# Batch steps shifted by half a step, with layer 1's sum over the dims on VectorE

**Profiler page.** How to read it: one execution, slowest core, us unless ns; L and a number is a source line. 1 busy time by engine, 2 the same in 40 slices (tenths; PEclk the granted TensorE clock), 3 DMA queues, 4 the chain that set the end, 5 groups by cost and what they waited for, 6 DMA issues and landing times.

```text
span 1161.6 us, 17395 instructions
## 1 busy us (share of the span) xinstructions
PE 1112.3 (96%) x6796; PEld 495.4 (43%) x6796; DVE 1097.6 (94%) x566; ACT 322.4 (28%) x525; POOL 944.7 (81%) x676
## 2 busy tenths in 40 slices
PE   1799999999999999999999999999999999999998
PEld 0333333334444443444444444444444444444556
DVE  0699999999999999999999999999999999999995
ACT  1022322232223232232223332322233232323222
POOL 7778888888888888888888888888888888885530
PEclk9999999999999999999999999999999999999999
DMA  3677567666556677556767755776765676766330
GB/s 107 233 254 243 170 196 234 229 229 219 159 199 219 226 228 248 166 174 209 243 213 244 218 174 181 224 234 218 247 197 165 192 239 220 237 211 197 124 73 1
DMA packets 117281, 232.12 MB, mean 200 GB/s; under 512 B 22304, under 2 KB 48048, under 8 KB 117200
## 3 DMA queue, kind: packets, MB, share of 16 engines
q1 hardware_dynamic: 64144, 160.97, 39.7%
q10 hardware_dynamic: 36672, 65.82, 19.5%
q0 software_dynamic: 16384, 4.23, 3.2%
HBM read 157.00 MB, written 8.40 MB: 142 GB/s over the span
## 4 chain that ended last, share of the span: by engine, by line
PE 78%; POOL 9%; DVE 5%; issue 3%; DMA 2%; SPq 1%; ACT 0%; ACTq 0%; POOLq 0%; DVEq 0%
PE acc L695 71%; DVE zv L462 5%; POOL zp L404 5%; POOL emb L390 4%; PE top_ps L823 2%; DMA rot<-x_rows 2%; PE acc L744 1%; PE top_ps L810 1%; PE top_ps L813 1%; SPq L334 1%; PE top_ps L768 1%; SPq L315 0%; DMA x_rows<-x0t 0%; PE top_ps L831 0%; POOL x_sum L415 0%
## 5 line engine op out<-in xcount | busy, mean ns | idle before, releaser
L462 DVE TENSOR_TENSOR zv<-x_ps,rot 128x2048 f32<-128x2048 f32 (+1 forms) x524 | 1077.9, 2132 | 35.7 <-DMA rot<-x_rows 20.9
L695 PE MATMUL acc<-zv,w_sb 128*64 128x512 f32 x3380 | 766.0, 593 | 4.6 <-DVE zv L462 3.8
L390 POOL DMA_INDIRECT emb<-tables,idx x512 | 488.2, 953 | 141.0 <-issue 131.3
L695 PEld LDWEIGHTS acc<-zv,w_sb 128*64 128x64 f32 x3380 | 275.8, 137 | 404.7 <-issue 335.4
L404 POOL TENSOR_TENSOR zp<-rot,x_rep 128x1024 f32<-128x1024 f32 x125 | 416.1, 3329 | 36.3 <-DMA x_rep<-x_sb 19.9
L528 ACT ACTIVATE x_ps<-x_rep 128x1024 f32<-128x1024 f32 x125 | 128.0, 1024 | 238.6 <-DVE zv L462 118.7
L695 PE MATMUL acc<-zp,w_sb 128*64 128x512 f32 x716 | 178.4, 594 | 7.8 <-POOL zp L404 7.8
L695 PE MATMUL acc<-zv,w 128*64 128x256 f32 x1024 | 120.2, 387 | 5.4 <-DVE zv L462 5.3
L695 PEld LDWEIGHTS acc<-zp,w_sb 128*64 128x64 f32 x716 | 54.8, 137 | 109.9 <-issue 81.3
L583 ACT ACTIVATE x_sb<-acc 128x256 f32<-128x256 f32 (+1 forms) x96 | 40.2, 453 | 200.4 <-PE acc L695 200.4
L695 PEld LDWEIGHTS acc<-zv,w 128*64 128x64 f32 x1024 | 71.2, 138 | 52.6 <-DVE zv L462 13.2
(11 more groups left out here) (54 smaller groups left out, 189.4 us busy)
## 6 DMA issues: line engine op xcount, KB each, us to landing
rot<-x_rows SPq DMA_DIRECT2D x256, 512.0 KB, 9.7
x_rep<-x_sb ACTq DMA_DIRECT2D x250, 256.0 KB, 4.1
quad<-x_rows SPq DMA_DIRECT2D x30, 512.0 KB, 3.8
emb<-tables,idx POOLq DMA_INDIRECT x512
x_rows<-x0t SPq DMA_DIRECT2D x248, 32.0 KB
w_sb<-w SPq DMA_DIRECT2D x2, 512.0 KB, 4.8
wt<-w_top SPq DMA_DIRECT2D x1, 512.0 KB, 6.6
wt<-w_top SPq DMA_DIRECT2D x1, 256.0 KB, 5.3
```

What stands on the lines that cost most here:

```text
L390: nc.gpsimd.indirect_dma_start(emb[s % EMBS][:, i, :], None, tables, bass.IndirectOffsetOnAxis(ap=idx[:, s, i:i + 1], axis=0)).then_inc(ga ...
L462: nc.vector.tensor_tensor(out=zv[:, n % RING, 0:tiles, :], in0=bass.AP(x_ps[slot(unit)], 0, [[STEP, P], [0, tiles], [1, STEP]]), in1=rot[s ...
L695: ins = nc.tensor.matmul(acc[bank][HID * ab:HID * ab + HID, 0:width], weights, z[:, ab * BANK + n * width:ab * BANK + (n + 1) * width], st ...
```

**Old kernel.**

| | before |
|---|---|
| time, median of 3 | 1162.87 us (1162.7 to 1163.0) |
| the profiled execution, its own time | 1163.36 us |
| its span in the trace | 1161.6 us |
| PE (TensorE matmul) busy | 1112.3 us, 96% |
| DVE (VectorE) busy | 1097.6 us, 94% |
| POOL (GpSimd) busy | 944.7 us, 81% |
| ACT (ScalarE) busy | 322.4 us, 28% |
| granted TensorE clock | full (9 of 9 tenths) in all 40 slices |

**Reference program.**

```python
e = stack([tbl_f[ids[:, f]] for f in range(32)], axis=1)        # (2048, 32, 16)
xk, outs = e, []
for W in (W0, W1, W2):                                          # W0 (32,32,64), W1 and W2 (32,64,64)
    xk = relu(einsum('bmd,bhd,mhk->bkd', e, xk, W))
    outs.append(sum(xk, axis=2))                                # over the 16 dims
h = concatenate([concatenate(outs, axis=1), dense_ctx], axis=1) # (2048, 208)
h = maximum(h @ W_top1 + b_top1, 0)                             # 512
h = maximum(h @ W_top2 + b_top2, 0)                             # 256
y = h @ W_top3                                                  # (2048, 1)
```

**Patch.** STEPS becomes 33: the first and the last step have 32 rows (512 columns) and the 31 between them 64. The 64 rows of steps 0 and 32 are those of the last half block; step 0 has its first 32 rows and step 32 the others. A block c below the last is now made of the steps 2c + 1 and 2c + 2. The start runs layers 0 and 1 and half of layer 2 of step 0 before layer 0 of step 1. VectorE's sum_dims is called for layer 1 too, one tensor_reduce per step, which reads x2_sb in its order of columns (16 apart for one row's dims), and TensorE folds layer 1's sums with one matmul where it had four. GpSimd keeps add_halves for layer 0 alone, with pieces of their own for the last block (add_last_halves, which waits for layer 0 of its step and adds the same two halves of that step). GpSimd makes 6 tiles in every step from 1 on, except in unit (1, 1, 0), which has none, and none in step 0. The columns of half steps are handled by slices that are left out here.

```diff
-STEPS = BATCH // STEP_B
-STEPS_PER_BLOCK = STEPS // BLOCKS
+STEPS = BATCH // STEP_B + 1
+STEPS_PER_BLOCK = BLOCK // STEP_B
 ...
+def places(s):
+    return ROWS_LO // 2 if s in (0, STEPS - 1) else ROWS_LO
+def first_place(s):
+    return ROWS_LO // 2 if s == STEPS - 1 else 0
+def run(s):
+    return DLOW * places(s)
+def half_columns(s):
+    return ROWS_HI * run(s)
+def part(s):
+    return (s + 1) % STEPS_PER_BLOCK
+def block_of(s):
+    return (s - 1) // STEPS_PER_BLOCK if s > 0 else BLOCKS - 1
+GATHER_ORDER = [(s, i) for s in range(STEPS) for i in range(places(s))]
 ...
-    order = [(0, 0), (0, 1), (1, 0)]
-    for t in range(STEPS):
+    order = [(0, 0), (1, 0), (0, 1), (2, 0), (0, 2), (1, 1)]
+    for t in range(1, STEPS):
 ...
-UNITS = [(layer, s, g) for layer, s in GROUPS for g in range(1 if layer == 0 else HALVES)]
-
-UNITS.insert(3, UNITS.pop(1))
-
-SELECTED = 5
+UNITS = [(0, 0, 0), (1, 0, 0), (1, 0, 1), (2, 0, 0), (0, 1, 0), (2, 0, 1), (1, 1, 0), (1, 1, 1), (0, 2, 0)]
+SPLIT = 7
+UNITS += [(layer, s, g) for layer, s in GROUPS[6:] for g in range(1 if layer == 0 else HALVES)]
+SELECTED = 7
 ...
-    return [1 - t % 2, 2] if layer == 0 else [t % 2]
+    if (layer, s) == (2, 0):
+        return [0]
+    return [t % 2, 2] if layer == 0 else [1 - t % 2]
 ...
-    if layer == 0 or (layer, s) == (1, 0) or (layer, s, g) == (1, 1, 0):
+    if layer == 0 or s == 0 or (layer, s, g) == (1, 1, 0):
         return []
-    if g == 1 or (layer == 2 and s % 4 == 3):
+    if g == 1:
 ...
-        xsum = [sb(f"x{n + 1}_sum", [P, STEPS_PER_BLOCK * ROWS_HI, RUN // 2]) for n in range(2)]
-        x3_sum = sb("x3_sum", [P, 2, STEPS_PER_BLOCK, STEP_B])
+        x1_sum = sb("x1_sum", [P, 2, STEPS_PER_BLOCK * ROWS_HI, RUN // 2])
+        x_sum = {n: sb(f"x{n + 1}_sum", [P, 3, STEPS_PER_BLOCK, STEP_B]) for n in (1, 2)}
 ...
-            def add_halves(layer, c):
-                pool.wait_ge(evacuated, GROUP[layer, 2 * c + 1] + 1)
+            def add_halves(c):
+                pool.wait_ge(evacuated, GROUP[0, 2 * c + 2] + 1)
                 if c > 0:
                     pool.wait_ge(top_written, TURN["fold01", c - 1] + 1)
                 pattern = [[STEPS_PER_BLOCK * BANK, P], [RUN, STEPS_PER_BLOCK * ROWS_HI], [1, RUN // 2]]
-                nc.gpsimd.tensor_tensor(out=xsum[layer][:, :, :], in0=bass.AP(xs[layer], 0, pattern),
-                                        in1=bass.AP(xs[layer], RUN // 2, pattern), op=ALU.add
-                                        ).then_inc(summed[layer], 1)
+                nc.gpsimd.tensor_tensor(out=x1_sum[:, 0, :, :], in0=bass.AP(xs[0], 0, pattern),
+                                        in1=bass.AP(xs[0], RUN // 2, pattern), op=ALU.add
+                                        ).then_inc(summed[0], 1)
+            def add_last_halves(s):
+                pool.wait_ge(evacuated, GROUP[0, s] + 1)
+                rows = [[STEPS_PER_BLOCK * BANK, P], [run(s), ROWS_HI], [places(s), DLOW // 2], [1, places(s)]]
+                out = x1_sum[:, 1, (s != STEPS - 2) * ROWS_HI:(s != STEPS - 2) * ROWS_HI + ROWS_HI, :]
+                nc.gpsimd.tensor_tensor(out=out.rearrange("p q (d b) -> p q d b", b=ROWS_LO)[:, :, :, first_place(s):
+                                                                                          first_place(s) + places(s)],
+                                        in0=bass.AP(xs[0], part(s) * BANK, rows),
+                                        in1=bass.AP(xs[0], part(s) * BANK + run(s) // 2, rows), op=ALU.add
+                                        ).then_inc(last_summed, 1)
+            def add_block(c):
+                if c < BLOCKS - 1:
+                    add_halves(c)
+                else:
+                    add_last_halves(STEPS - 2)
+                    add_last_halves(STEPS - 1)
 ...
-                if (layer, s, g) == (1, 1, 1):
-                    add_halves(0, 0)
-                if (layer, g) == (2, 1) and s % 2 == 1 and s + 1 < STEPS:
-                    add_halves(0, (s + 1) // 2)
-                if (layer, g) == (2, 0) and s % 2 == 0:
-                    add_halves(1, s // 2)
+                if (layer, s, g) == (1, 2, 1):
+                    add_block(0)
+                if (layer, g) == (2, 1) and s % 2 == 0 and s + 2 < STEPS:
+                    add_block(s // 2)
 ...
-            def sum_dims(s):
-
-                c = s // STEPS_PER_BLOCK
-                dve.wait_ge(evacuated, GROUP[2, s] + 1)
-                if c > 1:
-                    dve.wait_ge(top_written, TURN["fold2", c // 2 - 1] + 1)
-                nc.vector.tensor_reduce(out=x3_sum[:, c % 2, s % STEPS_PER_BLOCK, :],
-                                        in_=xs[2][:, s % 2, :].rearrange("p (b d) -> p b d", d=DLOW),
-                                        axis=mybir.AxisListType.X, op=ALU.add).then_inc(summed[2], 1)
+            def sum_dims(layer, s):
+                c = block_of(s)
+                dve.wait_ge(evacuated, GROUP[layer, s] + 1)
+                if 1 < c < BLOCKS - 1:
+                    dve.wait_ge(top_written, TURN["fold2", c // 2 - 1] + 1 if layer == 2 else TURN["fold01", c - 2] + 1)
+                sums = x_sum[layer][:, sum_place(c), part(s), :].rearrange("p (q b) -> p q b", q=ROWS_HI)
+                order = "p (q d b) -> p q b d" if layer == 1 else "p (q b d) -> p q b d"
+                nc.vector.tensor_reduce(out=sums[:, :, first_place(s):first_place(s) + places(s)],
+                                        in_=xs[layer][:, part(s), 0:half_columns(s)].rearrange(order, q=ROWS_HI, d=DLOW),
+                                        axis=mybir.AxisListType.X, op=ALU.add).then_inc(summed[layer], 1)
 ...
+                if (layer, s, g) == (2, 0, 1):
+                    sum_dims(1, 0)
+                if (layer, s, g) == (1, 2, 1):
+                    sum_dims(1, 1)
+                if (layer, g) == (2, 1) and 0 < s < STEPS - 1:
+                    sum_dims(1, s + 1)
                 if layer == 0 and s >= 3:
-                    sum_dims(s - 3)
+                    sum_dims(2, s - 3)
                 if (layer, s, g) == (2, STEPS - 2, 0):
-                    sum_dims(STEPS - 3)
+                    sum_dims(2, STEPS - 3)
                 if (layer, s, g) == (2, STEPS - 1, 1):
-                    sum_dims(STEPS - 2)
+                    sum_dims(2, STEPS - 2)
 ...
+                if (layer, s, g) == (1, 0, 1):
+                    evacuate(1, 0)
                     squares(1)
                 if (layer, s) == (0, 1):
                     evacuate(0, 1)
+                    load_x_rep(1, 1, 1)
+                if (layer, s, g) == (2, 0, 1):
                     order(2)
-                    load_x_rep(1, 1, 1)
+                    write_scratch(2, [1])
+                    evacuate(2, 0)
+                    squares(2)
 ...
+            def fold_halves(out, layer, c):
+                return nc.tensor.matmul(out, fold[:, :], x_sum[layer][:, sum_place(c), :, :], start=True, stop=True)
+            def block_columns(c, d):
+                return x1_sum[:, int(c == BLOCKS - 1), :, d * ROWS_LO:(d + 1) * ROWS_LO]
             def top_fold01(c):
-                for layer in range(2):
-                    pe.wait_ge(summed[layer], c + 1)
+                if c < BLOCKS - 1:
+                    pe.wait_ge(summed[0], c + 1)
+                    pe.wait_ge(summed[1], STEPS_PER_BLOCK * (c + 1) + 1)
+                else:
+                    pe.wait_ge(last_summed, 3)
+                    pe.wait_ge(summed[1], STEPS)
                 pe.wait_ge(top_read, TURN["fold01", c])
                 for d in range(DLOW // 2):
-                    for layer in range(2):
-                        ins = nc.tensor.matmul(top_ps[HID * layer:HID * layer + HID, 0, :], fold[:, :],
-                                               block_columns(layer, c, d), start=d == 0, stop=d == DLOW // 2 - 1)
+                    if d == 0:
+                        fold_halves(top_ps[HID:P, 0, :], 1, c)
+                    ins = nc.tensor.matmul(top_ps[0:HID, 0, :], fold[:, :], block_columns(c, d), start=d == 0,
+                                           stop=d == DLOW // 2 - 1)
                 ins.then_inc(top_written, 1)
 ...
-                    select_hidden(0, 0)
-                    select_hidden(0, 1)
-                if (layer, s, g) == (1, 0, 1):
-                    if first == 0:
-                        select_fields(1)
-                    else:
-                        select_hidden(1, 0)
+                    select_hidden(1, 0, 0)
+                    select_hidden(1, 0, 1)
+                if (layer, s, g) == (2, 0, 0):
+                    select_hidden(2, 0, 0)
+                    select_fields(1)
+                if (layer, s) == (0, 1):
+                    select_hidden(2, 0, 1)
+                if (layer, s, g) == (2, 0, 1):
+                    select_hidden(1, 1, 0)
```

(84 more changed lines are left out.)

107 lines of the change are left out of this document (59 added, 48 removed).

**Predicted.** VectorE and TensorE together were taken to bound the steady part. 1162.9 + 5 (reductions) + 1.5 (smaller operations) - 7 (start) - 2 (end) = 1160, taken as 1159 us because TensorE's slower half may absorb more; range 1151 to 1168.

**After the run.** Slower: a run takes 2.0% more time than it did.

| | before | after |
|---|---|---|
| time, median | 1162.82 us (1162.7 to 1163.0) | 1187.35 us (1183.39 to 1188.01) |
| span in the trace | 1161.6 us | 1185.1 us |
| PE busy | 1112.3 us | 1129.2 us |
| DVE busy | 1097.6 us | 1118.5 us |
| POOL busy | 944.7 us | 942.5 us |

The change makes the kernel slower: the ratio of the times is 1.0204, with a 95% interval of 1.0181 to 1.0226. The times of after also spread over 4.6 us, where those of before lie within 0.3 us.

What follows compares the result with a forecast made beforehand.

Steps and rivals of the forecast that it cites:

- the quarter tile: VectorE, each step: a quarter of a tile is taken away; a tile is 1.1 us, so the quarter saves 0.28.
- GpSimd is not the limit: Steady part: GpSimd loses layer 1's additions, gains 8 tiles and does not bound the kernel; no time was charged.
- One reduction per step, 678 ns: VectorE, each step: the change adds one reduction for layer 1, sized at 678 ns.
- net +0.4 us a step: VectorE, steady part: added reduction less 0.28 for a quarter tile, +12 us over 31 steps before slack.
- Of which the slack takes about 7: Steady part: VectorE's idle time absorbs about 7 of the +12 us, leaving +5 us.
- 1.5 for smaller operations: Half steps: work is split into smaller operations at the same columns, costing +1.5 us.
- I count -7 us: Start: 8 gathers instead of 16 bring rows 7.6 us earlier, smaller rot tiles 1 us more, some returns; net -7 us.
- waits of 3 us for step 0's three layers: Start: step 0's three layers run one after the other, each waiting some 3 us, which returns some of the gain.
- Shorter by some 2 us: End: last four pairs, evacuation and reduction run on half the columns; the serial stretch after the last product shortens by 2 us.
- The other side: Whole kernel: start's bubbles eat its gain and VectorE pays all 12 us, about 1168 us; chance of slower 0.25.

**Why the prediction was wrong.**

It forecast 1159 us, 4 us faster, within 1151 to 1168; the kernel took 1187.35 us, 24.5 us slower.

**The cause.** The main cause is VectorE's new reduction for layer 1. It lifts VectorE's own work in a step, less the quarter tile that was taken off, to 34.54 us, above the 34.24 that a whole step took before, and it does so in every step. Put alone into the kernel before, in its whole steps and with its tile counts, it brought 1180.03 us against 1163.21, with VectorE busy for 275.00 of 275 us. The second cause stands beside it: the changed list of units lets the gathers slip, so that a step's rot tiles arrive late. With 6 more gathers put into a gap of GpSimd's the changed kernel took 1179.71 us and not 1187.35. With those 6 gathers and seven eighths of layer 1's sum left out it took 1166.34 us.

In that order the 24.5 us divide into 7.6 for the late loads, 13.4 for the long reduction and 3.5 for the rest. By its trace, whose span is 2.9 us above that of before, the rest is a start that is 5.2 us longer, an end that is 1.6 longer, and 28 steady steps of 34.10 us that give 3.9 back. In the other order the reduction is worth 5.5 and the loads 15.5, as leaving out seven eighths of the sum alone left 1181.85 us: either cause by itself keeps the kernel near 1180 us. In that run's profiled execution, the slowest of four, VectorE's waits in front of its products were 21.5 us in 600, against 7.5. The half steps with layer 1's sum left to GpSimd were not run.

**What bounds the steady part: right of VectorE and TensorE, wrong of GpSimd.** The first two were named as full there, with about 0.25 us a step to spare on VectorE. With the reduction added to the kernel before, the step went from 34.24 to 34.84 us and VectorE never waited. But "GpSimd is not the limit" was read from a busy share of 81%. Between 300 and 900 us of the kernel before, GpSimd was idle for 77 us, nearly all of it in the gaps of its gathers, and no gap was longer than 0.3 us: it had no room either. So it has little room to catch up when its gathers are late. With the reduction shortened and the loads in time the step stayed at 34.10 us, with TensorE busy for 274.70 of 275 us and GpSimd waiting for 2.6 us in 600.

**"One reduction per step, 678 ns", net +0.4 us a step: mis-sized.** The size was taken from layer 2's reduction, 0.68 us, which reads neighbouring columns. Layer 1's reads columns 16 apart, 64 bytes, and took 1.00 us; reading as many elements from neighbouring columns it took 0.67. A step in which VectorE doesn't wait went to 34.54 us, over the 34.24 of the average step before. So the net per step is 0.63 us and not 0.4 (0.91 us of occupied time less 0.28 for the quarter tile), 20 us over 31 steps where 12 were counted. The Trainium skill, "SBUF — State Buffer", section "Door 1: The DMA port swizzle", has 16-byte lines in this memory, a penalty for each access that crosses to a new line, and 4 float32 as the stride that is free; the 1.00 us at a stride of 16 elements against 0.67 agrees with it. No other stride was tried. For the products, the Trainium skill, "VectorE: DVE Perf Modes", section "The perf-mode tier table", gives 2293 ns for a float32 tensor_tensor of 2048 elements from SBUF; here, with one operand in PSUM, the traces have 2271 to 2319 in the mean.

**"Of which the slack takes about 7": true in the kernel before, not in the changed one.** In the kernel before, with the reduction alone, the slack did take its part: 28 us of new reductions cost 17. In the changed kernel new waits came on top and nothing was absorbed: the step took 34.90 us, 0.36 over VectorE's own 34.54, some 10 us in 28 steps. Of the 23.5 us between the spans 18.6 lie in these 28 steps, where the prediction had 5 for the reductions and 1.5 for smaller operations. The 1.5 was given without a row, and no run isolates it.

**The gathers: the step that was missing.** The prediction counted gathers for the start alone. GpSimd issues 4 after each of its units, and the list it walks lost two units, so each step's rows come later. The loads of rot tiles started 8.5 us ahead of the product that needs them, where they had started 13.1 us ahead, and one takes 9.8 us. With the 6 extra gathers they started 12.5 us ahead, for loads of 11.6 us, and the products' waits fell from 7.5 to 2.5 us in 600. GpSimd's gathers stand behind its products, and these waited 15.7 us in 600 for their input, where before they never did; that late work holds the next gathers back in turn is likely, but was not tried.

**"I count -7 us" at the start: wrong in sign.** The first product did come 9.9 us earlier, at 24.86 us; a gather costs 1.25 us with its issue gap and not 0.95, so 8 fewer are 10 us. But the start as a whole is 4.6 us longer. Layer 1 of step 2 now follows layer 0 of the same step with one half unit between, and VectorE waits 6.53 us for evacuation, reload and fill; ScalarE, which makes these in order, reorders step 3 only after that, and its rot tiles cost 3.85 and 0.95 us more. The prediction charged waits of 3 us for step 0's three layers and none for the steps behind it.

**"Shorter by some 2 us" at the end: it came, and was spent ahead of it.** From the end of the last product (1172.06 us) to the end there are 13.0 us where there were 16.3. But from the last steady reduction to that product VectorE waits for 6.0 us where it waited for 3.7, 1.64 of them for ScalarE in front of a reduction of layer 2, and layer 1's last two reductions take 1.4 us. So the whole stretch is 0.3 us longer once the half step is allowed for.

**The other side.** The strongest case against the forecast was 1168 us: the start eats its gain, and VectorE pays all 12 us of its extra work. Its direction was right; it lacked the slower reading at a stride, and the late loads.

**What to carry to other kernels.**

Where an engine is 99% busy, an operation moved onto it is paid in full once a small slack is used up (17 of 28 us in the kernel before, all of it in the changed one), and it has to be priced by its own access pattern: a reduction that reads columns 64 bytes apart cost half as much again as one over neighbouring columns. Where transfers are issued by position in a list of units, a change of the list moves their lead over the use; compare the lead with the time to landing in the trace. A busy share can hide a full engine: GpSimd at 81% had, from 300 to 900 us, no idle time but gaps of 0.3 us around its gathers. When lifting one suspected limit changes little, lift both before clearing either: here a cut that was worth 5.5 us alone was worth 13.4 us once the other limit was gone.

**What the runs showed of the hardware.**

TensorE's granted clock fell for a while behind a gap in its own work. The stretches of the kernel after around the wait at 78 us (columns as in the stretches above):

```profile
80.00:85.00 5.00, 0.00 (x0) 0.00 (x0) 0.46 (x1) 1.03 (x1) 1.53 (x1) 0.87 0.73 193
85.00:90.00 5.00, 3.02 (x8) 1.13 (x10) 5.00 (x3) 2.90 (x5) 4.55 (x3) 0.50 0.26 31
90.00:95.00 5.00, 5.00 (x24) 1.81 (x22) 5.00 (x4) 0.20 (x1) 4.37 (x4) 0.95 0.46 128
```

TensorE did nothing from 80 to 85 us, and the granted clock was 0.50 (1.2 of 2.4 GHz) from 85 to 90 us. It was again at 0.56 from 110 to 115 us, after 3.3 and 2.9 us of work in two stretches of 5. In the kernel before it was 1.00 over the first 94 us. VectorE was busy in the whole of those low stretches. The second fall cost it nothing that can be seen. In the changed kernel whose layer 1 reduction reads neighbouring columns, that fall was missing (1.00 from 105 to 125 us). From the product behind the wait to the first steady reduction it took 54.0 us (86.72 to 140.73) against 54.5 (84.54 to 139.05), and its two shorter reductions account for the difference.

The times were uneven where loads came late: the three kernels with late rot tiles spread over 4.6 to 13.3 us, the one whose VectorE was full over 1.2 us. Lateness doesn't explain it all: the changed kernel with 6 more gathers spread over 2.5 us, with 8 more over 4.3, and with 6 more and the shortened sum over 4.7. What varies there stays open.
